# Identity products in TensorE's gaps, and more transfers for the first attention's loads, in an eight-layer kernel on eight cores

## The chip, the cores and the metric

The kernel runs on the 8 cores of one Trainium2 chip, four on each of two dies. Each core runs the same program on its share of the work, and the cores exchange nothing. The metric is the device time of the slowest core in microseconds; a run's time is the median of several executions. TensorE (PE) multiplies matrices, VectorE (DVE), ScalarE (ACT) and GpSimd (POOL) do the rest of the arithmetic, and SyncE (SP) issues transfers.

## The reference

`x` is 4 x 1024 x 128 in fp32. Eight residual layers follow one another, each on a normalised `x` (LayerNorm over the 128 features):

```
x = x + attn_a(ln(x))      # 16 heads, latent q and kv, rotary part, causal softmax over 1024
x = x + ffn(ln(x))         # silu(x Wg) * (x Wu), times Wd, hidden 384
x = x + attn_b(ln(x))      # 16 query heads, one shared key and value head, causal
x = x + ffn(ln(x))
x = x + scan(ln(x))        # h = lam_t * h + b_t, 32 states, then y = h Wc + u * Dp
x = x + moe(ln(x))         # rms norm, 16 experts, top 4, swiglu
x = x + delta(ln(x))       # gated delta rule: S = a(S - b (S k) k') + b v k', o = q S
x = x + moe(ln(x))
```

Matrix products are in fp32, but for those of the first attention's and second attention's scores, whose operands are bf16 in parts (the sum of three bf16 parts stands for one fp32 number).

## The kernel before

The program is a row of sixteen stages: `load`, then project, attend and out of the first attention, the MLP, project, attend and out of the second attention, the second MLP, the scan, the first experts, then project, invert, scan and out of the delta rule, and the last experts. `class Stage` opens the semaphores, SBUF and PSUM of one stage. Within a stage each engine has a queue of its own, written out by hand and tied to the others by semaphores. A stage ends when all five engines have come to its end (`all_engine_barrier`), so that nothing of the next one starts before the slowest engine is through, SP's issues of transfers included. Within an attend, 1024 queries are worked off in quads of heads and blocks of keys: PE makes scores, ACT takes exponentials, DVE masks and adds, PE sums the values.

Most stages end in a norm tail (`class NormTail`): DVE takes means and variances of the new rows of `X` (a half of 512 tokens at a time), ACT or DVE scales them, and PE turns them (`turn_half`, four 128x128 transposes through the identity `C["ident"]`) into `XnT`, which the next stage multiplies. While DVE and ACT work on a half, PE waits.

The first attention's operands go through DRAM. `project_a` makes the parts of queries and keys and stores them (SP and ACT issue); then `RotaryScratch.load` brings the stacked operands `Q` and `K` back, for a pass `it` (0 or 1) and a half of the tokens `g` (0 or 1) at a time, with bf16 parts in rows: nine combinations of parts times 8 rows, and nine times 4 for the rotary half. One load is six transfers on SP's queue: all 72 rows of `Q` at once, with a source that names the same 24 rows three times (`repeated`), three of `K` with 24 rows each that name 8 rows three times, one of 36 rows for the rotary queries, and one of 36 plain rows for the rotary keys. The first of these loads is issued at the end of `project_a`; the others by SP in `attend`, once the projection's stores have landed. In `attend`, `make_scores(0, 0, 0)` waits for the first load (`s_load[0]`), and from `i == FIRST_OWN` on for the second, `s_own`, whose rows are the core's own half; `make_scores(1, ...)` waits for the loads of the second pass (`s_load[1]`).

In the second attention (`attend_shared`) PE first makes rows of scores from which DVE takes maxima (21 `make_unit`s ahead of the steady part); it waits for `s_load[0]`, with 24-row loads of plain rows on SP. In `recurrence` an `output(t)` is two small products for each of eight token tiles. In `delta_scan` eight chunks follow one another, each a chain of products with a copy by ACT or DVE between them; `FIRST` is 4, and up to chunk 4 no queries are answered.

Of the kernel before, what the change touches and what calls it, by code (L numbers as in the profile page):

```python
# [45 lines left out]
class Stage:  # L46
# [30 lines left out]
    def block(self):  # L77
        return self.ctx.enter_context(self.nc.Block())

# [411 lines left out]
def load_x(nc, x_in, consts, X, XnT, C, s_tables, GWT, ints, RW, W, Vs):  # L491


    with Stage(nc, "load") as st:
# [3 lines left out]
        s_set = st.sem("set")  # L498
        RW.begin(st)
# [20 lines left out]
        @block.tensor  # L520
        def _(pe):
            pe.wait_ge(s_ident, 16)
            RW.turn_low(pe, C["ident"][:, :])
            tail.turn_half(pe, 0)
            RW.product(pe)
            tail.turn_half(pe, 1)
# [14 lines left out]
        def _(dve):  # L541
            dve.wait_ge(s_x[0], 16)
# [10 lines left out]
def gated_mlp(nc, name, X, XnT, C, GWT, ahead=None):  # L553
# [3 lines left out]
    with Stage(nc, name) as st:  # L557
# [28 lines left out]
        def _(pe):  # L586
# [31 lines left out]
            for b in range(NW):  # L618
                tail.turn_half(pe, b)

# [42 lines left out]
class RotaryScratch:  # L663
# [15 lines left out]
    def load(self, sp, Q, K, it, g, sem):  # L679

        heads = slice(it * 4, it * 4 + 4)

        def repeated(rows):
            return rows.rearrange("r h t -> r (h t)").rearrange("(o r) n -> o r n", o=1).to_broadcast([PARTS, rows.shape[0], 4 * WW])

        sp.dma_start(Q[0:QC, it, g, :, :], repeated(self.q[g].rearrange("b (d h) t -> (b d) h t", h=H)[:, heads, :])).then_inc(sem, 16)
        for a in range(PARTS):
            n = PARTS * DH  # L690
            sp.dma_start(K[a * n:(a + 1) * n, it, g, :, :],
                         repeated(self.k[g, a].rearrange("(d h) t -> d h t", h=H)[:, heads, :])).then_inc(sem, 16)
        sp.dma_start(Q[QC:QC + QR, it, g, :, :],
                     repeated(self.qr[g].rearrange("b (d h) t -> (b d) h t", h=H)[:, heads, :])).then_inc(sem, 16)
# [4 lines left out]
LOADS_A = 1 + PARTS + 2  # L699


def project_a(nc, name, XnT, C, s_tables, GWT, RW, scratch, parts, Vs, Q, K, s_sent, s_load):
# [3 lines left out]
    with Stage(nc, name) as st:  # L706
# [49 lines left out]
        def _(pe):  # L756
# [12 lines left out]
            pe.wait_ge(s_turned, 2 * NW)  # L769
            GWT.turn(pe, C["ident"][:, :])  # L770

# [65 lines left out]
def attend(nc, name, Vs, OT, C, scale, scratch, Q, K, s_sent, s_load):  # L837
# [3 lines left out]
    with Stage(nc, name) as st:  # L841
# [41 lines left out]
        def _(pe):  # L883
            def make_scores(it, u, i):
                n = NQ * u + i

                if i == 0:
                    pe.wait_ge(s_load[it], 16 * LOADS_A * (NW if it else 1))
                if it == 0 and i == FIRST_OWN:
                    pe.wait_ge(s_own, 16 * LOADS_A)  # L890
# [47 lines left out]

            make_scores(0, 0, 0)
# [69 lines left out]
def project_out(nc, name, X, XnT, OT, C, w_o, EX=None):  # L1009
# [3 lines left out]
    with Stage(nc, name) as st:  # L1013
# [29 lines left out]
        def _(pe):  # L1043
# [34 lines left out]
            for b in range(NW):  # L1078
                tail.turn_half(pe, b)

# [73 lines left out]
def project_b(nc, name, XnT, wide, parts, scratch, Vs, Q, K, s_sent, s_load):  # L1154


    with Stage(nc, name) as st:
# [4 lines left out]
        p_v = st.ps("p_v", [P, NW, TW, P])  # L1162
        s_q = st.sem("q")
# [484 lines left out]
def recurrence(nc, name, X, XnT, C, SW, gain, M, EX, gates):  # L1648


    with Stage(nc, name) as st:
# [42 lines left out]
        def _(pe):  # L1694
# [16 lines left out]
            for t in range(NT):  # L1711
                output(t)
# [1040 lines left out]
```

## Time and profile before

| | |
|---|---|
| time before, median of three runs | 615.18 us (614.07 to 618.06) |
| the profiled execution's own time | 613.26 us |
| its span (slowest core, core 0) | 611.2 us |
| spans of cores 0 to 7 | 611.2, 608.4, 611.0, 608.6, 610.1, 609.0, 605.1, 596.4 us |
| mean granted TensorE clock, cores 0 to 7 | 0.828, 0.824, 0.820, 0.824, 0.832, 0.824, 0.863, 0.863 |
| busy on core 0 | PE 500.4 us (82%), DVE 355.3, ACT 298.4, POOL 103.5 |

Times in the rows below are microseconds from the start of the span. "Idle before" is the time for which an engine had nothing to do ahead of an instruction, with what ended it. The granted clock is 1.00 at TensorE's full 2.4 GHz and 0.50 at 1.2 GHz. In fp32 a product is two PE records and a transpose is one. PE's busy time includes the pipelined latency of a product, and its ends are modelled. `SPq` is the queue of SP, where the time is that for which an issue occupies it.

### The profile page before, as it was taken

How to read it: one execution, taken by the hardware profiler on the slowest of the kernel's cores; microseconds unless marked ns; L12 is line 12 of the kernel's file. 1: busy time of each engine (PE TensorE's matmuls, PEld its weight loads, DVE VectorE, ACT ScalarE, POOL GpSimd, SP SyncE). 2: the span in 40 equal slices, each digit the busy share in tenths (PEclk: the TensorE clock that was granted, in tenths of full speed). 3: DMA queues.
4: the chain of work that ended last, by engine and by line, in shares of the span. 5: the costliest groups of instructions: out<-in, count | busy, mean ns of one | idle time of the engine just before them, and what ended most of it. 6: DMA issues, size and time to landing. Idle time of an engine off the chain costs nothing. (4 is left out here: it accounts for less than half of the span.)

```text
span 611.2 us, 9294 instructions; the slowest of 8 cores (596.4 to 611.2 us)
## 1 busy us (share of the span) xinstructions
PE 500.4 (82%) x3319; PEld 291.7 (48%) x3319; DVE 355.3 (58%) x857; ACT 298.4 (49%) x511; POOL 103.5 (17%) x124
## 2 busy tenths in 40 slices
PE   4603989998797299999998978798999758978796
PEld 2302443453453144434433363555677537966475
DVE  3802657784434288987885062565788746433486
ACT  3513768885434115446666863434235553533442
POOL 3340000000002100000000000011666544021165
PEclk9855778888687659979999996876999977977699
DMA  7432222100000532110000000001000000000000
GB/s 192 106 113 81 88 88 87 68 2 4 7 0 22 131 66 71 36 36 1 3 2 2 1 5 4 3 1 40 1 2 1 1 1 0 1 1 1 2 0 18
DMA packets 17325, 19.68 MB, mean 32 GB/s; under 512 B 3712, under 2 KB 15168, under 8 KB 17024
## 3 DMA queue, kind: packets, MB, share of 16 engines
q1 hardware_dynamic: 15824, 17.92, 10.4%
q10 hardware_dynamic: 1456, 1.16, 0.8%
q8 instruction: 27, 0.44, 0.3%
q14 instruction: 18, 0.15, 0.1%
HBM read 15.53 MB, written 3.31 MB: 31 GB/s over the span
## 5 line engine op out<-in xcount | busy, mean ns | idle before, releaser
L962 ACT ACTIVATE attn0s_Pr<-attn0s_scores 128x1024 f32<-128x1024 f32 x72 | 69.3, 1023 | 39.5 <-PE attn0s_scores L896 39.5
L1395 PE MATMUL attn2s_rows<-attn_K,attn_Q 72*128 72x512 bf16 (+3 forms) x192 | 58.7, 369 | 13.0 <-DMA attn_Q<-attn_q 11.4
L896 PE MATMUL attn0s_scores<-attn_Q,attn_K 108*128 108x128 bf16 (+3 forms) x288 | 46.5, 319 | 26.5 <-DMA attn_K<-attn_kr 26.5
L1478 ACT ACTIVATE attn2s_Pr<-attn2s_scores 128x1024 f32<-128x1024 f32 (+1 forms) x48 | 41.2, 884 | 52.1 <-PE attn2s_scores L1417 36.9
L1519 DVE TENSOR_REDUCE attn2s_near<-attn2s_rows 128x1 f32<-128x384 f32 (+3 forms) x88 | 51.9, 637 | 24.2 <-PE attn2s_rows L1401 23.3
L2004 POOL TENSOR_TENSOR X<-X,moe_part 128x512 f32<-128x512 f32 x44 | 55.9, 1269 | 48.0 <-DVE X L1958 30.4
L1844 PEld LDWEIGHTS moe_y<-experts_w2T,moe_glu 128*128 128x128 f32 x384 | 50.4, 193 | 22.1 <-issue 20.6
L1835 PE MATMUL moe_h<-XnT,experts_w1T 128*128 128x512 f32 x96 | 53.5, 650 | 4.3 <-PEq L59 4.3
L980 DVE TENSOR_SCALAR attn0s_Pr<-attn0s_Pr 128x1024 f32<-128x1024 f32 x56 | 38.5, 693 | 27.2 <-ACT attn0s_Pr L962 26.8
L1904 ACT ACTIVATE moe_glu<-moe_limited 128x512 f32<-128x512 f32 x48 | 30.2, 630 | 46.2 <-DVE moe_limited L1928 46.2
L1844 PE MATMUL moe_y<-experts_w2T,moe_glu 128*128 128x128 f32 x384 | 50.8, 277 | 0.0
L896 PEld LDWEIGHTS attn0s_scores<-attn_Q,attn_K 108*128 108x128 bf16 x288 | 23.6, 112 | 56.2 <-DMA attn_K<-attn_kr 28.5
L1928 DVE TENSOR_SCALAR moe_limited<-moe_h,experts_b 128x512 f32<-128x512 f32 x48 | 35.9, 749 | 16.1 <-PE moe_h L1835 15.9
L1519 DVE TENSOR_REDUCE attn2s_far<-attn2s_rows 128x1 f32<-128x512 f32 x64 | 40.5, 683 | 6.1 <-PE attn2s_rows L1395 6.1
L1478 ACT ACTIVATE attn2s_Pr<-attn2s_scores,c_tables 128x1024 f32<-128x1024 f32 x32 | 33.8, 1111 | 17.0 <-PE attn2s_scores L1422 16.8
L1438 PE MATMUL attn2s_summed<-attn2s_Pr,attn_V 128*32 128x128 f32 (+3 forms) x576 | 40.1, 394 | 0.0
L1395 PEld LDWEIGHTS attn2s_rows<-attn_K,attn_Q 72*128 72x128 bf16 x192 | 17.8, 106 | 45.1 <-DVE attn2s_near L1519 12.9
L1938 DVE TENSOR_TENSOR moe_part<-moe_y,routes 128x512 f32<-128x512 f32 x48 | 33.1, 689 | 6.0 <-PE moe_y L1844 1.4
L1422 PE MATMUL attn2s_scores<-attn_Q,attn_K 75*128 75x512 bf16 (+3 forms) x160 | 35.1, 323 | 1.3 <-ACT attn2s_Pr L1478 1.1
L978 DVE SCALAR_TENSOR_TENSOR attn0s_Pr<-attn0s_Pr,c_tables 128x1024 f32<-128x1024 f32 x16 | 18.9, 1223 | 26.1 <-ACT attn0s_Pr L962 26.1
L135 POOL TENSOR_SCALAR scan_t_gcol<-scan_t_gcol 128x1 f32<-128x1 f32 x1 | 0.2, 233 | 196.9 <-DMA scan_t_gcol<-in_L_ffn_scale_dram 196.9
L1191 POOL MEMSET attn_K<- 75x1024 bf16 x1 | 0.9, 947 | 150.5 <-POOLq L59 150.5
(371 smaller groups left out, 865.2 us busy)
## 6 DMA issues: line engine op xcount, KB each, us to landing
attn_Q<-attn_q SPq DMA_DIRECT2D x8, 288.0 KB
attn_K<-attn_k SPq DMA_DIRECT2D x24, 96.0 KB
attn_Q<-attn_q SPq DMA_DIRECT2D x6, 384.0 KB
experts_raw<-in_L_ffn_mlp_w_dram SPq DMA_DIRECT2D x4, 512.0 KB
attn_Q<-attn_qr SPq DMA_DIRECT2D x8, 144.0 KB
attn_K<-attn_kr SPq DMA_DIRECT2D x8, 144.0 KB
c_tables<-const_tables_dram SPq DMA_DIRECT2D x1, 897.5 KB, 10.1
attn0w_tab<-const_turn_dram SPq DMA_DIRECT2D x1, 896.0 KB, 7.5
```

Of the source, the lines that this page charges most:

```text
L896: mm = pe.matmul(scores[:, half(n, j // 2), j % 2, at:at + w], K[:, it, kb // TW, j, kb % TW * P:(kb % TW + 1) * P], Q[:, it, q0 // WW, j, ...
L962: act.activation(Pr[:, n % NPR, 2 * h:2 * h + 2, :], scores[:, half(n, h), :, :], ACT.Exp, scale=scale).then_inc(s_exp, 1)
L980: dve.tensor_scalar(w, w, lo, hi, ALU.max, ALU.min).then_inc(s_clip, 1)
L1395: mm = pe.matmul(bank[:, at:at + n], Q[0:QC, half, it, j, qb % TW * P:(qb % TW + 1) * P], K[0:QC, k0:k0 + n], start=(at == 0), stop=not di ...
L1422: mm = pe.matmul(scores[:, h, j % 2, at:at + w], K[:, kb * P:(kb + 1) * P], Q[:, half, it, j, q0 % WW:q0 % WW + w], start=True, stop=True)
L1438: mm = pe.matmul(summed[32 * j:32 * j + 32, q0 % WW:q0 % WW + w], Vs[:, kb, :], pr, start=(first and m == 0), stop=True, skip_group_check= ...
L1478: act.activation(Pr[:, slot(n), 2 * h:2 * h + 2, 0:w], scores[:, h, :, 0:w], ACT.Exp, bias=C["far"][:, 1:2] if unseen else 0.0, scale=scal ...
L1519: dve.reduce_max(dst, src, AX_X).then_inc(s_read, 1)
L1835: pe.matmul(h[:, n % 2, :], EX.w1T[:, e, :], XnT[:, groups[g] * WW:(groups[g] + 1) * WW], start=True, stop=True).then_inc(s_h, 1)
L1844: mm = pe.matmul(y[:, n % RINW, i, :], glu[:, n % RINW, i * P:(i + 1) * P], EX.w2T[:, e, :], start=True, stop=True)
L1928: dve.tensor_scalar(limited[:, n % RINW, :], h[:, n % 2, :], EX.b1[:, n % E:n % E + 1], LIMIT, ALU.add, ALU.min).then_inc(s_lim, 1)
L2004: pool.tensor_tensor(xt, xt, part[:, n % RINW, :, :], ALU.add).then_inc(s_sum, 1)
```

## The change

A function `stream` issues `n` products of the identity with itself, 128x128 in fp32, into a PSUM bank that nobody reads (a spare one, or one that is free just then). It does so at the places below, 256 products in all:

- `load`: 11 products of zeros as soon as a memset is done, then 2, one behind each turn, and 4 more at the end;
- norm tails: 3 to 4 ahead of each `turn_half`, 5 at the end of the stage (both MLPs, both `project_out`s), 2, 3 and 8 in `recurrence`, 8 and 5 in the first experts' stage (behind a new wait for the last sum), 8 and 8 in `delta_out`;
- `project_a`: 12 ahead of `GWT.turn` and 9 behind it; `attend`: 12 ahead of the first scores and 5 ahead of the wait for `s_own`;
- `project_b`: 10 at the end; `attend_shared`: 28 ahead of the wait for the loads, one behind each unit of rows until the steady part;
- `recurrence`: one behind each `output`; `delta_project`: 18 ahead of the wait for `s_fin`, 5 at the end;
- `delta_scan`: two in each of the first five chunks, 5 at the end.

And `RotaryScratch.load` issues plain rows only: for each part three transfers of 8 rows, one of 24 and one of 12, and the 36 plain rows as before: 16 transfers in the place of 6, with the same bytes. `s_load[0]`'s wait now stands ahead of `make_scores`, behind the 12 products.

```diff
+def stream(pe, C, spare, n):
+    for _ in range(n):
+        pe.matmul(spare, C["ident"][:, :], C["ident"][:, :], start=True, stop=True, skip_group_check=True)
...
             for b in range(NW):
+                stream(pe, C, up[:, 0, 0:P], 3)
                 tail.turn_half(pe, b)
+            stream(pe, C, up[:, 0, 0:P], 5)
...
-        def repeated(rows):
-            return rows.rearrange("r h t -> r (h t)").rearrange("(o r) n -> o r n", o=1).to_broadcast([PARTS, rows.shape[0], 4 * WW])
-        sp.dma_start(Q[0:QC, it, g, :, :], repeated(self.q[g].rearrange("b (d h) t -> (b d) h t", h=H)[:, heads, :])).then_inc(sem, 16)
+        straight = self.q[g].rearrange("b (d h) t -> (b d) h t", h=H)[:, heads, :]
+        turned = self.qr[g].rearrange("b (d h) t -> (b d) h t", h=H)[:, heads, :]
+        n, r = PARTS * DH, PARTS * DR
         for a in range(PARTS):
-            n = PARTS * DH
-            sp.dma_start(K[a * n:(a + 1) * n, it, g, :, :],
-                         repeated(self.k[g, a].rearrange("(d h) t -> d h t", h=H)[:, heads, :])).then_inc(sem, 16)
-        sp.dma_start(Q[QC:QC + QR, it, g, :, :],
-                     repeated(self.qr[g].rearrange("b (d h) t -> (b d) h t", h=H)[:, heads, :])).then_inc(sem, 16)
+            sp.dma_start(Q[a * n:(a + 1) * n, it, g, :, :], straight).then_inc(sem, 16)
+            for b in range(PARTS):
+                at = a * n + b * DH
+                sp.dma_start(K[at:at + DH, it, g, :, :],
+                             self.k[g, a].rearrange("(d h) t -> d h t", h=H)[:, heads, :]).then_inc(sem, 16)
+            sp.dma_start(Q[QC + a * r:QC + (a + 1) * r, it, g, :, :], turned).then_inc(sem, 16)
         sp.dma_start(K[QC:QC + QR, it, g, :, :], self.kr[g].rearrange("a (r j) t -> (a r) j t", j=4)).then_inc(sem, 16)
...
-LOADS_A = 1 + PARTS + 2
+LOADS_A = 2 * PARTS + PAIRS + 1
...
             pe.wait_ge(s_turned, 2 * NW)
+            stream(pe, C, p_t[:, 1, 1, 0:P], 12)
             GWT.turn(pe, C["ident"][:, :])
+            stream(pe, C, p_t[:, 1, 1, 0:P], 9)
...
-                if i == 0:
-                    pe.wait_ge(s_load[it], 16 * LOADS_A * (NW if it else 1))
+                if i == 0 and it:
+                    pe.wait_ge(s_load[it], 16 * LOADS_A * NW)
                 if it == 0 and i == FIRST_OWN:
+                    stream(pe, C, summed[:, 0, 0:P], 5)
                     pe.wait_ge(s_own, 16 * LOADS_A)
...
+            stream(pe, C, summed[:, 0, 0:P], 12)
+            pe.wait_ge(s_load[0], 16 * LOADS_A)
             make_scores(0, 0, 0)
...
+            stream(pe, C, scores[:, 0, 0, 0:P], 28)
             pe.wait_ge(s_load[0], 16 * LOADS_B)
...
-            made = units_up_to(units_by(0))
+            while made < units_by(0):
+                made = units_up_to(made + 1)
+                stream(pe, C, scores[:, 0, 0, 0:P], 1)
...
             if tail:
+                pe.wait_ge(s_sum, N)
+                stream(pe, C, y[:, 0, 0, :], 8)
                 tail.turn_half(pe, 1)
+                stream(pe, C, y[:, 0, 0, :], 5)
...
                 if c > FIRST:
                     query(c - 1)
+                else:
+                    stream(pe, C, spare, 1)
                 pe.wait_ge(s_u, c + 1)
```

Three places show what stands in the queues. The first is TensorE from the end of `project_a` (`attn0p`) into the first `attend` (`attn0s`), before:

```order
L766 MATMUL attn0p_p_v<-attn0w_wide,XnT 128x128 x4
L348 MATMUL attn0p_p_t<-c_ident,gate_wide 128x128 x9
L57 UNCONDITIONAL_BRANCH
L882 UNCONDITIONAL_BRANCH
L896 MATMUL attn0s_scores<-attn_Q,attn_K 128x128 x16
L896 MATMUL attn0s_scores<-attn_Q,attn_K 128x384
```

and with the change, where L84 is the product in `stream`:

```order
L783 MATMUL attn0p_p_v<-attn0w_wide,XnT 128x128 x4
L84 MATMUL attn0p_p_t<-c_ident 128x128 x12
L354 MATMUL attn0p_p_t<-c_ident,gate_wide 128x128 x9
L84 MATMUL attn0p_p_t<-c_ident 128x128 x9
L57 UNCONDITIONAL_BRANCH
L901 UNCONDITIONAL_BRANCH
L84 MATMUL attn0s_summed<-c_ident 128x128 x12
L916 MATMUL attn0s_scores<-attn_Q,attn_K 128x128 x16
L916 MATMUL attn0s_scores<-attn_Q,attn_K 128x384
L916 MATMUL attn0s_scores<-attn_Q,attn_K 128x128
```

The products stand on both sides of `GWT.turn` and, in the next stage, ahead of the first scores and their wait.

The second place is SP's queue of the first load, issued within `project_a`, before:

```order
L688 DMA attn_Q<-attn_q 72x1x2048
L691 DMA attn_K<-attn_k 24x1x2048 x3
L693 DMA attn_Q<-attn_qr 36x1x2048
L695 DMA attn_K<-attn_kr 36x2048
L57 UNCONDITIONAL_BRANCH
L867 UNCONDITIONAL_BRANCH
```

and with the change:

```order
L706 DMA attn_Q<-attn_q 24x2048
L709 DMA attn_K<-attn_k 8x2048 x3
L711 DMA attn_Q<-attn_qr 12x2048
L706 DMA attn_Q<-attn_q 24x2048
L709 DMA attn_K<-attn_k 8x2048 x3
L711 DMA attn_Q<-attn_qr 12x2048
L706 DMA attn_Q<-attn_q 24x2048
L709 DMA attn_K<-attn_k 8x2048 x3
L711 DMA attn_Q<-attn_qr 12x2048
L712 DMA attn_K<-attn_kr 36x2048
L57 UNCONDITIONAL_BRANCH
```

Six transfers have become sixteen, all ahead of SP's end of the stage (the branch).

The third place is TensorE at the start of `delta_scan` (`delta6r`), two chunks, before:

```order
L2440 MATMUL delta6r_p_u<-delta_V,XnT 128x128
L2445 MATMUL delta6r_p_u<-delta6r_ST,delta_WT 128x128
L2458 MATMUL delta6r_p_st<-delta6r_U,delta6r_kd 128x128
L2440 MATMUL delta6r_p_u<-delta_V,XnT 128x128
L2445 MATMUL delta6r_p_u<-delta6r_ST,delta_WT 128x128
L2458 MATMUL delta6r_p_st<-delta6r_U,delta6r_kd 128x128
```

and with the change:

```order
L2480 MATMUL delta6r_p_u<-delta_V,XnT 128x128
L2485 MATMUL delta6r_p_u<-delta6r_ST,delta_WT 128x128
L84 MATMUL delta6r_spare<-c_ident 128x128
L2500 MATMUL delta6r_p_st<-delta6r_U,delta6r_kd 128x128
L84 MATMUL delta6r_spare<-c_ident 128x128
L2480 MATMUL delta6r_p_u<-delta_V,XnT 128x128
L2485 MATMUL delta6r_p_u<-delta6r_ST,delta_WT 128x128
L84 MATMUL delta6r_spare<-c_ident 128x128
L2500 MATMUL delta6r_p_st<-delta6r_U,delta6r_kd 128x128
L84 MATMUL delta6r_spare<-c_ident 128x128
```

One product now stands ahead of the `p_st` pair, which waits for ACT's `U`, and one behind it.

## Rows read from the trace of the kernel before

**Rows 1.** The page, 2: TensorE's granted clock in 40 slices of 15.3 us, tenths

```profile
PEclk9855778888687659979999996876999977977699
```

**Rows 2.** Windows: stretch, length, busy us by engine, clock, DMA share, GB/s

```profile
161.10:167.90 6.80, 5.13 (x9) 2.12 (x9) 0.06 (x1) 2.82 (x7) 0.00 (x0) 0.50 0.05 11
188.40:195.20 6.80, 5.36 (x11) 1.73 (x11) 0.69 (x1) 2.31 (x8) 1.31 (x3) 0.50 0.06 19
202.20:229.40 27.20, 18.30 (x74) 8.48 (x74) 15.27 (x35) 3.33 (x3) 0.00 (x0) 0.50 0.43 97
266.90:273.70 6.80, 6.80 (x36) 2.22 (x29) 4.39 (x8) 2.67 (x5) 0.00 (x0) 0.50 0.28 79
365.90:376.10 10.20, 8.17 (x16) 3.67 (x16) 2.08 (x9) 4.59 (x13) 0.00 (x0) 0.50 0.03 5
393.20:400.00 6.80, 5.36 (x9) 1.34 (x10) 1.29 (x2) 2.99 (x7) 0.32 (x2) 0.50 0.05 9
406.90:423.90 17.00, 13.80 (x40) 9.08 (x41) 8.99 (x57) 8.72 (x20) 3.60 (x8) 0.50 0.11 29
488.80:495.60 6.80, 5.60 (x14) 3.73 (x14) 2.03 (x5) 3.10 (x8) 1.99 (x4) 0.50 0.01 2
502.40:512.70 10.30, 7.06 (x33) 6.90 (x34) 3.98 (x7) 4.38 (x15) 4.35 (x7) 0.50 0.00 0
543.40:557.10 13.70, 12.11 (x46) 10.24 (x47) 4.03 (x13) 4.29 (x15) 2.71 (x5) 0.50 0.00 1
563.90:577.50 13.60, 9.12 (x28) 5.84 (x27) 5.15 (x28) 7.64 (x16) 2.04 (x6) 0.50 0.01 1
```

**Rows 3.** Timeline of PE, first attention: start, us, instruction [idle before <- releaser]

```profile
45.44 3.59 PE L896 MATMUL attn0s_scores<-attn_Q,attn_K 108*128 108x128 bf16 x24 [13.82 <-DMA attn_K<-attn_kr]
58.93 1.89 PE L896 MATMUL attn0s_scores<-attn_Q,attn_K 108*128 108x256 bf16 x8 [9.90 <-DMA attn_K<-attn_kr]
...
79.37 1.89 PE L896 MATMUL attn0s_scores<-attn_Q,attn_K 108*128 108x128 bf16 x16 [2.77 <-DMA attn_K<-attn_kr]
```

**Rows 4.** Windows of core 0: stores and load, load alone, second attention's loads

```profile
28.00:33.90 5.90, 2.42 (x9) 1.64 (x9) 2.69 (x6) 2.41 (x8) 1.80 (x2) 0.50 0.84 188
36.00:44.00 8.00, 0.00 (x0) 0.00 (x0) 0.00 (x0) 0.00 (x0) 4.25 (x3) 0.50 0.19 76
206.00:210.00 4.00, 0.00 (x0) 0.00 (x0) 0.00 (x0) 0.00 (x0) 0.00 (x0) 0.50 0.71 173
```

**Rows 5.** Timeline: SP's issues of the loads, and the next stage's first instruction

```profile
28.27 0.88 SPq L688 DMA_DIRECT2D attn_Q<-attn_q  x1
...
32.11 0.60 SPq L695 DMA_DIRECT2D attn_K<-attn_kr  x1
33.99 1.28 ACT L951 ACT_TABLE_LOAD   x1 [1.86 <-PEq L59]
...
211.32 1.12 SPq L1252 DMA_DIRECT2D attn_Q<-attn_q  x3
```

**Rows 6.** Timeline of PE: first products of the first projection

```profile
13.19 3.73 PE L760 MATMUL attn0p_p_t<-XnT,attn0w_wturn 128*112 128x512 f32 x4 [1.19 <-PEq L59]
```

**Rows 7.** Timeline of PE: four 128x128 records cold, eight at full clock

```profile
510.53 1.06 PE L2290 MATMUL delta6i_bankA<-delta6i_kbT,delta6i_kT 128*128 128x128 f32 x4
...
578.37 1.05 PE L1844 MATMUL moe_y<-experts_w2T,moe_glu 128*128 128x128 f32 x8
```

**Rows 8.** Transfers issued from 28 to 60 us: KB, us to landing

```profile
attn_k<-attn_parts ACTq DMA_DIRECT2D x1, 384.0 KB, 15.0
```

**Rows 9.** The line of the MLPs' second product: count, ns min/median/max

```profile
L593 PE MATMUL mlp_up<-XnT,gate_weights x24: 592/698/1061, 165.3 to 384.8; 128*128 128x512 f32 x24
```

**Rows 10.** Timeline of PE, delta scan: one pair at full clock, one cold

```profile
541.77 0.49 PE L2458 MATMUL delta6r_p_st<-delta6r_U,delta6r_kd 128*128 128x128 f32 x2 [0.35 <-ACT delta6r_U L2492]
...
543.49 0.80 PE L2458 MATMUL delta6r_p_st<-delta6r_U,delta6r_kd 128*128 128x128 f32 x2 [0.35 <-ACT delta6r_U L2492]
```

**Rows 11.** Window of core 0: the first experts' stage

```profile
416.00:488.00 72.00, 64.77 (x354) 46.01 (x354) 56.70 (x123) 30.73 (x56) 38.08 (x30) 0.94 0.04 9
```

More of the change, by code:

```diff
@@ L498, in load_x @@
         s_set = st.sem("set")
+        s_blank = st.sem("blank")
+        blank = st.sb("blank", [P, P])
+        spare = st.ps("spare", [P, WW])[:, 0:P]
         RW.begin(st)
@@ L521, in _ @@
         def _(pe):
+            pe.wait_ge(s_blank, 1)
+            stream(pe, {"ident": blank}, spare, 11)
             pe.wait_ge(s_ident, 16)
             RW.turn_low(pe, C["ident"][:, :])
-            tail.turn_half(pe, 0)
+            stream(pe, C, spare, 2)
+            for t in range(TW):
+                tail.turn(pe, t)
+                stream(pe, C, spare, 1)
             RW.product(pe)
-            tail.turn_half(pe, 1)
+            for t in range(TW, NT):
+                tail.turn(pe, t)
+                stream(pe, C, spare, 1)
+            stream(pe, C, spare, 4)
         @block.scalar
@@ L1078, in _ @@
             for b in range(NW):
+                stream(pe, C, p_h[:, 0, 0, :], 4 - b)
                 tail.turn_half(pe, b)
+            stream(pe, C, p_h[:, 0, 0, :], 5)
         @block.scalar
@@ L1212, in _ @@
                 mm.then_inc(s_v, 1)
+            stream(pe, C, spare, 10)
         @block.scalar
@@ L1712, in _ @@
                 output(t)
+            stream(pe, C, banks[:, 4, 0:P], 3)
             tail.turn_half(pe, 0)
@@ L1715, in _ @@
             gates.score(pe, 0)
+            stream(pe, C, p_w[:, P:2 * P], 2)
             tail.turn_half(pe, 1)
             gates.score(pe, 1)
+            stream(pe, C, p_w[:, P:2 * P], 8)
         @block.scalar
@@ L2114, in _ @@
                     mm.then_inc(s_all, 1)
+            stream(pe, C, spare, 18)
             pe.wait_ge(s_fin, 3)
@@ L2118, in _ @@
             mm.then_inc(s_sum, 1)
+            stream(pe, C, spare, 5)
         @block.scalar
@@ L2466, in _ @@
                     answer(c - 1)
+                else:
+                    stream(pe, C, spare, 1)
             query(NCH - 1)
             answer(NCH - 1)
+            stream(pe, C, spare, 5)
         @block.scalar
@@ L2572, in _ @@
                 pe.matmul(y[:, i % 2, :], gT[:, i, :], wo[:, :], start=True, stop=True).then_inc(s_y, 1)
+            stream(pe, C, spare, 8)
             tail.turn_half(pe, 0)
             gates.score(pe, 0)
+            stream(pe, C, spare, 8)
         @block.scalar
```

11 lines of the change are left out of this document (9 added, 2 removed).

## The prediction

> **What bounds the kernel now.** I read the page's slices first: TensorE's granted clock moves between 5 and 9 tenths of full speed all through the span [rows 1]. Then I cut core 0's span at the places where it changes. Outside the first attention there are eleven stretches at 0.50, that is 1.2 GHz instead of 2.4: together 126 us, with PE busy for 97 of them [rows 2]. Ten of the eleven begin with little PE work: a stage's norm tail, its closing barrier, or a wait for loads. PE then does the next stage's first products slowly, and the clock comes back only behind a run of dense work. Third, the PE timeline of the first attention. It has three waits for the loaded operands: 13.82, 9.90 and 2.77 us [rows 3], 26.5 us in which nothing is computed. Last, the DMA columns beside the first wait: a share of 0.19 at 76 GB/s, which is three of sixteen engines, while the second attention's loads of plain rows run at 0.71 and 173 GB/s [rows 4]. So two things bind here: a few slow transfers at the start, and a clock that falls in the gaps.
>
> **The split loads.** Each load had 6 transfers and gets 16; there are 8 such loads, all issued by SP. The nearest rows for the price of an issue are these: three 24-row transfers of the second attention cost SP 1.12 us, 0.37 each, and the six old ones ran from 28.27 to 32.71, 0.74 each [rows 5]. I take 0.47, nearer to the plain form since the new ones are plain: 16 x 0.47 = 7.5 us, with ends 5.9 and 11.8. The next stage's first instruction starts at 33.99, 1.28 us behind SP's last issue: SP holds back the projection's end [rows 5]. A warm clock in the projection brings the stores, and with them the first issue, forward by about half of its first four cold products, 3.73 / 2 = 1.85 us [rows 6], to 26.4. Then SP is done at 33.9 and the next stage starts at 35.2, 1.2 us later than now. The first load shares the engines with the stores, which run at a share of 0.84 and 188 GB/s [rows 4]; its 0.86 MB (288 + 3 x 96 + 144 + 144 KB) are there at 36 or so, and PE's first wait is gone. In its place stand 12 new identity products. Four records take 1.06 us cold, as long as eight warm ones, 1.05 [rows 7]; without the latency of the last one that is about 0.22 and 0.11 a record, and a product has two: 0.44 cold, 0.22 warm. Twelve cold ones take 5.3 us, to 40.5. The first scores need 3.6 [rows 3], to 44.1, then five more products, to about 46. The core's own load, the second, waits for the projection's stores to land: the last took 15.0 us beside the repeated load [rows 8]. Stores and first load together are 2.0 MB, through at about 37 at 188 GB/s; the own load is then issued from 37 to 44.5 and lands at about 46.5. So its scores begin near 46.5 and not at 58.93 [rows 3]: -12.4. The third wait, 2.77 us, goes if the later loads are as fast, and with it part of the cold products behind it, 1.3 us. Sum **-16.5 us**, with ends -6.4 (0.74 an issue: the next stage from 39.5, own load at about 52.5, third wait left) and -20.
>
> At this place a rule of the Trainium skill bears on the size: DMA: Bandwidth & Descriptors, section "Why a DMA increments its semaphore by 16 and not by 1", says that a transfer runs on the largest number of engines up to 16 that divides the slowest dimension of both sides. The row's 0.19 agrees with it for the repeated sources, whose slowest dimension is 3; by it the new 24- and 12-row transfers would use 12 engines and the 8-row ones 8.
>
> **The clock, stretch by stretch.** I take PE's busy time of [rows 2] times what a faster clock takes off. A 128x512 product lasts 592 ns at full clock, 698 at 0.81 and 1061 at 0.50 [rows 9]: dense work saves 0.44 of its cold time, or 0.34 where the clock only comes to 0.81. The delta scan's pair of short products lasts 0.49 us warm and 0.80 cold [rows 10], 0.39 less; since ACT and DVE stand between such products, I use 0.35 for mixtures. By stretch:
> 161.1, the first MLP's first products (4.5 of 5.13 us), to 0.81: -1.5. 188.4, second projection: 5.36 x 0.35 = -1.9. 202.2, the second attention's start: at most 18.30 x 0.35 = 6.4, but DVE is busy beside it for 15.27 and works on the rows that PE makes, so between 0 and -6.4; I take -3.0, the middle. The 28 products there stand in a gap of 8 us that ends when the loads land; they need 6.2 us warm, and cold 12.3, which would be +4. 266.9 has no new product near it: 0. 365.9: 6.1 us of dense work x 0.44 = -2.7. 393.2: 5.36 x 0.44 = -2.3. 406.9: the recurrence's last 7 us x 0.35 = -2.5, less a product behind each of eight outputs (8 x 0.22 = 1.8, since PE is what bounds these) and the products at the end, 0.7; and the experts' first 6 us x 0.44 = -2.6. 488.8: 5.60 x 0.35 = -2.0. 502.4: 7.06 x 0.35 = -2.5. 543.4, the delta scan: 12.11 x 0.35 = -4.2; its 10 products lie in waits such as the 0.35 us for ACT [rows 10], which hold a warm one and not a cold one (0.1 each, +0.2 for the few that are cold). 563.9: 9.12 x 0.35 = -3.2, less 0.4 for products. Sum -25.3. The products at the end of six other stages run past the work that ended these: 5 x 0.22 to 0.27, less what lies beside ACT's last copies, 0.3 to 0.6 each, +2.6 in all. Those of the load stage lie under its DMA: 0, or some 0.4 at its end. The new wait in the experts' stage is for a sum that the tail behind it needs anyway, and nothing else is queued there: 0.
>
> That leaves -22.7 if the clock stays up everywhere. I don't believe all of it: the time is that of the slowest of eight cores, the clock falls at 266.9 with PE busy all the time, and a core that keeps its clock in one tail may lose it in another. I take three quarters, **-17**, with ends -8 and -24.
>
> **The sum.** The profiled execution took 613.26 us (span 611.2): 613.26 - 16.5 - 17 = 579.8. The median of the runs shown, 615.18, lies 1.9 above it, so I predict 581 for a median.
>
> **The rivals.** *Streams that don't hold the clock.* The identity products may be too few, or the clock may fall anyway, as it does at 266.9 [rows 2]. Then the loads alone give -16.5, and the products cost what they cost cold: twice 2.6 at the ends and 3.5 at the outputs, less what lies in gaps, some +6: 613.26 - 16.5 + 6 + 1.9 = about 605. Against it: each rise of the clock stands behind dense work, and the gaps to be filled are of a few us. *Loads that stay slow.* At 0.74 us an issue, -6.4 there and -17 from the clock: about 592. For it: the repeated ones took that; against it: the plain ones didn't [rows 5].
>
> *Slower than before: the 0.81 clock spreads.* Between the third and the twelfth slice the clock stands near 0.8 wherever it isn't cold, and comes to 1.00 only behind them [rows 1]. A denser PE on all cores could hold 0.81 to the end. Price: products last 698 ns instead of 592 [rows 9], 18%. On PE's 64.8 us in the experts' stage [rows 11] and some 30 in the last one that is +17, on the second MLP's 19 us +3.4, on half of the steady second attention (102 us) +9, and on the delta stages some +7: +36.5. Against it stand -16.5 and, with clocks that rise only to 0.81, -13: +7, so about 622. It decides from the point on which 0.81 holds for more than four fifths of the time behind 188 us. Against it: the experts' stage has 65 us of PE work without it, at 0.94 on average with its cold start [rows 11]. The Trainium skill's page TensorE: Matmul & The Clock Gate has in part 1 a note on a peak-current limiter, by which a die goes to 13/16 of its clock while three or more of its cores run dense matmuls; that would be this rival. The first attention's rows agree with it, the experts' stage doesn't.
>
> **How the numbers follow.** The forecast has 0.62, streams without effect 0.14 (605), slow loads 0.14 (592), 0.81 spreading 0.10 (from 600, where it holds for half of that time, to 622). The range 567 to 605 takes in the forecast's ends (615.2 less 20 and 24 is 571, and a little less where the second attention gives all it can) and the two rivals on its side. About 1%, 6 us, is what a measurement of this kernel tells from no change: faster 0.88, same 0.06, slower 0.06.
>
> **What would show it.** Right: SP's last issue of the projection near 34 us, PE's waits for operand loads under 3 us in all, a DMA share over 0.5 in the loads, PEclk at 1.00 or 0.81 where rows 2 have 0.50, above all where the second MLP, both experts' stages, the inversion and the delta scan begin. Wrong: identity products at 0.44 us each between a wait and the work it holds back, a wait for the own load over 5 us, or 0.81 in the experts' stages. A time over 605 would mean that the clock part gave nothing; one under 567, that the first waits weren't all that the loads cost.

## The result, and the profile after

| | before | changed |
|---|---|---|
| median | 615.32 us (614.07 to 618.06, 4 runs) | 582.11 us (578.53 to 584.82, 4 runs) |
| ratio, 95% interval | | 0.9447 (0.9384 to 0.951) |
| profiled execution | 613.26 us | 583.14 us |
| PE's waits for operand loads in the first attention, core 0 | 26.5 us | 1.0 us |
| the same, over the eight cores | 24.5 to 32.8 us | 1.0 to 4.0 us |

The changed kernel is 33.2 us faster, 5.5% by the ratio. In the later runs most executions of every kernel, the one before included, took longer on some cores at a lower mean clock, and most of the profiled ones show 0.81 there for tens of microseconds, so the experiments are compared below by stages over the cores that show no 0.81 in them (the undisturbed ones), and the medians of their whole times aren't used.

The cores' list of the changed kernel: span and mean clock. Before, core 0 had 0.828.

```profile
core 0: 571.1 us, clock 0.954
core 1: 581.2 us, clock 0.936
core 2: 564.3 us, clock 0.963
```

The spread between cores stays, 564 to 581 us, but it has another source than before, as will be seen.

The page's row of the clock, which answers to [rows 1] (slices of 14.5 us, core 1):

```profile
PEclk9969799989999889999999999659989997999988
```

Where [rows 1] swings between 5 and 9 all along, the clock now stays at 8 or 9 from the sixth to the twenty-fifth slice. Then come a 6 and a 5, in the scan, a 7 in the delta rule, and eights in both experts' stages.

The timeline of PE in the first attention, core 0, answers to [rows 3] (start, us, instruction, idle before):

```profile
36.59 5.03 PE L84 MATMUL attn0s_summed<-c_ident 128*128 128x128 f32 x24 [4.68 <-PEq L59]
41.46 1.49 PE L916 MATMUL attn0s_scores<-attn_Q,attn_K 108*128 108x128 bf16 x20
...
46.08 1.05 PE L916 MATMUL attn0s_scores<-attn_Q,attn_K 108*128 108x256 bf16 x8 [1.05 <-DMA attn_K<-attn_kr]
```

SP's issues of the first load and the first of the own load, with [rows 5] as their counterpart:

```profile
27.61 0.36 SPq L706 DMA_DIRECT2D attn_Q<-attn_q  x1
28.00 2.06 SPq L709 DMA_DIRECT2D attn_K<-attn_k  x3
...
34.95 0.36 SPq L712 DMA_DIRECT2D attn_K<-attn_kr  x1
36.55 0.29 SPq L706 DMA_DIRECT2D attn_Q<-attn_q  x1
36.88 0.97 SPq L709 DMA_DIRECT2D attn_K<-attn_k  x3
```

And the DMA share while they run (windows of core 0, columns as in [rows 2]), which answers to [rows 4]:

```profile
28.00:36.00 8.00, 3.23 (x27) 2.80 (x25) 1.65 (x5) 1.24 (x3) 0.75 (x1) 0.89 0.92 199
36.50:42.50 6.00, 5.91 (x41) 5.88 (x42) 0.00 (x0) 1.81 (x3) 5.82 (x4) 0.62 0.68 154
```

The sixteen issues take 27.61 to 35.31, 7.70 us or 0.48 each. The share is 0.92 and 0.68, no longer 0.19; the first of these windows has the projection's stores in it as well, which with the old load came to 0.84, so 0.68 is the one to set beside 0.19. The 12 products stand where PE waited for 13.82 us, and the own scores begin at 46.08 instead of 58.93, with 1.05 us of waiting left. The third wait is gone on core 0; on cores 1, 3 and 5 2.3 to 2.6 us of it remain.

The scan is where the changed kernel loses. Four rows of PE on core 0 and four on core 2: the wait ahead of the outputs, two outputs' second product, and the next stage's first product.

```profile
356.79 0.29 PE L1738 MATMUL scan_p_w<-c_ident,scan_b1raw 16*128 16x16 f32 x1 [2.29 <-DMA experts_gb<-in_L_ffn_gate_b_dram]
...
362.19 0.80 PE L1729 MATMUL scan_y<-scan4w_diag,XnT 128*128 128x128 f32 x2
...
364.07 0.80 PE L1729 MATMUL scan_y<-scan4w_diag,XnT 128*128 128x128 f32 x2
...
382.99 1.10 PE L1868 MATMUL moe_h<-XnT,experts_w1T 128*128 128x512 f32 x2 [0.92 <-PEq L59]
```

```profile
356.97 0.29 PE L1738 MATMUL scan_p_w<-c_ident,scan_b1raw 16*128 16x16 f32 x1 [0.73 <-DMA experts_gb<-in_L_ffn_gate_b_dram]
...
362.84 0.49 PE L1729 MATMUL scan_y<-scan4w_diag,XnT 128*128 128x128 f32 x2
...
363.89 0.49 PE L1729 MATMUL scan_y<-scan4w_diag,XnT 128*128 128x128 f32 x2
...
373.75 2.64 PE L1868 MATMUL moe_h<-XnT,experts_w1T 128*128 128x512 f32 x5 [0.92 <-PEq L59]
```

An output takes 1.88 us on core 0 (362.19 to 364.07) and 1.05 on core 2. On core 0 the clock fell to 0.50 in the second output, at 358.5, and stood there until the next stage, although PE had had no idle time since 356.79:

```profile
365.90:376.00 10.10, 10.10 (x41) 8.89 (x41) 5.64 (x37) 3.15 (x10) 3.37 (x8) 0.50 0.00 0
```

Four cores (0, 1, 4, 6) lost it so, with 28 to 32 us for the scan; the other four need 21 to 23. Before, every core needed 22.1 to 22.6.

Last, the 0.81 clock. Before, core 0 had it in the first attention; now it stands in the experts' stage, in two pieces (windows of core 0):

```profile
417.40:426.30 8.90, 8.90 (x46) 6.48 (x45) 6.22 (x9) 2.52 (x4) 5.71 (x5) 0.81 0.00 1
431.40:441.90 10.50, 10.50 (x51) 7.47 (x51) 8.95 (x21) 7.22 (x13) 6.48 (x6) 0.81 0.01 2
```

### The profile page after: what moved, and what is told of

Read it like the earlier page. It is cut to its first block and busy times, and to the rows that moved or that the text cites. A ratio compares the mean times of both kernels' runs of the same rounds, so it can differ in the third digit from the quotient of the medians.

```text
span 581.2 us, 10395 instructions; the slowest of 8 cores (564.3 to 581.2 us)
## 1 busy us (share of the span) xinstructions
PE 524.0 (90%) x3831; PEld 342.8 (59%) x3831; DVE 353.2 (61%) x858; ACT 297.5 (51%) x511; POOL 103.5 (18%) x124
## 3 DMA queue, kind: packets, MB, share of 16 engines
q1 hardware_dynamic: 16856, 17.93, 12.1%
## 5 line engine op out<-in xcount | busy, mean ns | idle before, releaser
L984 ACT ACTIVATE attn0s_Pr<-attn0s_scores 128x1024 f32<-128x1024 f32 x72 | 69.3, 1024 | 12.6 <-PE attn0s_scores L916 11.7
L1877 PEld LDWEIGHTS moe_y<-experts_w2T,moe_glu 128*128 128x128 f32 x384 | 52.8, 201 | 23.2 <-issue 21.0
L1421 PE MATMUL attn2s_rows<-attn_K,attn_Q 72*128 72x512 bf16 (+3 forms) x192 | 53.9, 338 | 1.7 <-DVE attn2s_far L1548 0.8
L1877 PE MATMUL moe_y<-experts_w2T,moe_glu 128*128 128x128 f32 x384 | 53.2, 285 | 0.0
L1002 DVE TENSOR_SCALAR attn0s_Pr<-attn0s_Pr 128x1024 f32<-128x1024 f32 x56 | 38.0, 692 | 11.3 <-ACT attn0s_Pr L984 11.2
L916 PE MATMUL attn0s_scores<-attn_Q,attn_K 108*128 108x128 bf16 (+3 forms) x288 | 39.4, 283 | 3.9 <-DMA attn_K<-attn_kr 3.6
L916 PEld LDWEIGHTS attn0s_scores<-attn_Q,attn_K 108*128 108x128 bf16 x288 | 20.7, 102 | 28.1 <-ACT attn0s_Pr L984 14.1
L1421 PEld LDWEIGHTS attn2s_rows<-attn_K,attn_Q 72*128 72x128 bf16 x192 | 16.9, 100 | 27.7 <-DVE attn2s_far L1548 10.7
L1448 PEld LDWEIGHTS attn2s_scores<-attn_Q,attn_K 75*128 75x128 bf16 x160 | 13.5, 99 | 17.6 <-ACT attn2s_Pr L1507 6.8
```

Of the source, the lines that this page charges most:

```text
L916: mm = pe.matmul(scores[:, half(n, j // 2), j % 2, at:at + w], K[:, it, kb // TW, j, kb % TW * P:(kb % TW + 1) * P], Q[:, it, q0 // WW, j, ...
L984: act.activation(Pr[:, n % NPR, 2 * h:2 * h + 2, :], scores[:, half(n, h), :, :], ACT.Exp, scale=scale).then_inc(s_exp, 1)
L1002: dve.tensor_scalar(w, w, lo, hi, ALU.max, ALU.min).then_inc(s_clip, 1)
L1421: mm = pe.matmul(bank[:, at:at + n], Q[0:QC, half, it, j, qb % TW * P:(qb % TW + 1) * P], K[0:QC, k0:k0 + n], start=(at == 0), stop=not di ...
L1448: mm = pe.matmul(scores[:, h, j % 2, at:at + w], K[:, kb * P:(kb + 1) * P], Q[:, half, it, j, q0 % WW:q0 % WW + w], start=True, stop=True)
L1877: mm = pe.matmul(y[:, n % RINW, i, :], glu[:, n % RINW, i * P:(i + 1) * P], EX.w2T[:, e, :], start=True, stop=True)
```

## The experiments

The table sets out stage lengths in us, from one stage's closing barrier to the next in the traces: the median over those cores whose clock shows less than 1 us of 0.81 in that stage (* where no core was free of it, over all). Some medians rest on few cores: from the first projection to the first MLP the kernel before has two free ones (6 and 7), and the changed kernel's first projection has two. "Loads" and "products" are the first two experiments, "again" is the changed kernel in another execution, "no ends" the sixth.

| stage | before | loads | products | changed | again | no ends |
|---|---|---|---|---|---|---|
| load | 13.3 | 13.4 | 14.2 | 13.9 | 13.8 | 12.7 |
| first project, attend | 129.6 | 108.5 | 127.7 | 105.9 | 107.6 | 106.5 |
| first out | 16.1 | 15.5 | 15.7 | 16.2 | 16.7 | 14.9 |
| first MLP | 25.2 | 24.6 | 23.3 | 23.3 | 23.3 | 22.5 |
| second project | 11.4 | 11.1 | 9.4 | 9.4 | 9.4 | 12.1 |
| second attend | 151.0 | 150.3 | 147.5 | 145.6 | 146.5 | 149.1 |
| second out | 16.1 | 16.1 | 16.8 | 16.8 | 16.8 | 16.0 |
| second MLP | 24.0 | 24.3 | 23.0 | 23.0 | 23.0 | 22.2 |
| scan | 22.4 | 22.4 | 28.0 | 25.2 | 25.2 | 20.5 |
| first experts | 72.1 | 72.3 | 70.4 | 73.6* | 70.5 | 71.7 |
| delta, four stages | 84.0 | 84.1 | 79.6 | 78.1 | 78.4 | 77.3 |
| last experts | 38.4 | 38.4 | 35.7 | 37.5* | 36.5 | 38.3 |
| sum | 603.6 | 580.9 | 591.3 | 568.3 | 567.5 | 563.7 |

**The loads alone.** The kernel before with the new transfers and no product:

```diff
-LOADS_A = 1 + PARTS + 2
+LOADS_A = 2 * PARTS + PAIRS + 1
```

(and `RotaryScratch.load` as in the change).

> The kernel before with the 16-transfer loads alone, no identity product. Theory of the prediction (each part adds): the own scores begin some 12 us earlier and the third wait goes, the 0.81 clock of the first attention stays: 615 - 16.5 = about 599, first attention about 98 us long on core 0. Rival, from the trace of the changed kernel, where the first attention ran at 1.00: the clock there follows from the shorter waits, not from the products; then another 13 us go in the first attention and 3 in the first MLP: about 583, and the products would be worth nothing in all.

Four executions took 589.0 to 599.5 us; the shortest is 19 to 20 us below the three shortest of the kernel before beside it (608.0 to 609.2). The undisturbed stages sum to 580.9, 22.7 less than before, with 4.0 us more for the projection and 25.1 less for the attention. PE's waits on core 0:

```profile
43.01 3.60 PE L893 MATMUL attn0s_scores<-attn_Q,attn_K 108*128 108x128 bf16 x24 [11.15 <-DMA attn_K<-attn_kr]
48.72 1.89 PE L893 MATMUL attn0s_scores<-attn_Q,attn_K 108*128 108x256 bf16 x8 [2.11 <-DMA attn_K<-attn_kr]
```

The second wait falls from 9.90 to 2.11 us, and there is no third. The first is only a little shorter, 11.15 us for 13.82: the new first load lands by 43.01, not long before the old one (45.44). In the kernel before, the waits on the two undisturbed cores were longer than on core 0 (cores 6 and 7: us in all, times, the longest):

```profile
PE attn0s_scores L896 <- DMA attn_K<-attn_kr: 32.8, 5, 13.7
```

```profile
PE attn0s_scores L896 <- DMA attn_K<-attn_kr: 29.0, 4, 12.9
```

With the loads alone the eight cores have 11.3 to 13.9 us of them. No core shows 0.81 in the first attention. But cores 2 and 3 have it later, in the experts' stage, where core 1 has 1.00 (windows of core 3 and of core 1):

```profile
405.00:459.00 54.00, 54.00 (x257) 38.59 (x256) 37.95 (x62) 21.14 (x36) 31.54 (x26) 0.81 0.00 1
```

```profile
405.00:452.00 47.00, 47.00 (x277) 34.65 (x276) 39.00 (x63) 21.13 (x37) 32.89 (x26) 1.00 0.00 1
```

So neither theory's place for the 0.81 clock holds: no product is in this kernel, and it stands where the kernel before had 1.00. The rival was near in the size of what the loads give (583); that the products would then be worth nothing is tried next.

**The products alone.** The changed kernel with the six old transfers:

```diff
-LOADS_A = 2 * PARTS + PAIRS + 1
+LOADS_A = 1 + PARTS + 2
```

> The changed kernel with the six old transfers per load: only the identity products are left. Theory: the loads are worth 16.5 us, so 582 + 16.5 = about 599, with waits of some 13 and 10 us for the loads back in the first attention. Rival (the 0.81 clock of the first attention goes away only where the loads are split, since the waits open it): 0.81 is back from about 24 to 184 us and costs another 16: about 613, no better than before.

The two shortest of six executions took 601.7 and 602.1 us, 0.9881 of before (0.9838 to 0.9923), which is less than 2%. The waits are back, the first two shorter with the products in front of them, the third longer (5.21 us for 2.77):

```profile
44.63 3.59 PE L919 MATMUL attn0s_scores<-attn_Q,attn_K 108*128 108x128 bf16 x24 [6.85 <-DMA attn_K<-attn_kr]
...
56.90 1.89 PE L919 MATMUL attn0s_scores<-attn_Q,attn_K 108*128 108x256 bf16 x8 [6.72 <-DMA attn_K<-attn_kr]
...
77.45 1.89 PE L919 MATMUL attn0s_scores<-attn_Q,attn_K 108*128 108x128 bf16 x16 [5.21 <-DMA attn_K<-attn_kr]
```

The stages sum to 591.3: 12.3 less than before. The parts add: 22.7 + 12.3 = 35.0, and the changed kernel has 35.3 less (36.1 in its second execution). Only the stages show this; by the shortest whole times the loads are worth 20 us and the products 7. The scan takes 28.0 us here, 5.6 more than before: it is the products that lengthen it.

**The scan: three runs.** Without the product behind each output; then with eight in the wait ahead of the outputs instead; then with both.

```diff
-                stream(pe, C, banks[:, 4, 0:P], 1)
```

> The changed kernel without the one product behind each output of the scan. In the changed kernel the scan takes 21 to 23 us on four cores and 28 to 32 on the four whose clock falls to 0.50 in the outputs. Theory: the clock falls through the wait ahead of the outputs, and the products only lengthen the cold chain, 0.43 each: cold cores 3 to 4 us shorter (24 to 28 us), warm ones up to 1.8 shorter, the median some 2 to 4 us lower, 578 to 580. Rival: the products hold the clock on the cores where it stays; without them all eight fall, and the time is 582 or more.

```diff
-                stream(pe, C, banks[:, 4, 0:P], 1)
...
+            stream(pe, C, banks[:, 4, 0:P], 8)
             pe.wait_ge(s_e, 64)
```

> As the run before, and 8 products in the scan's wait for the experts' small tables, ahead of the outputs, where the slowest cores of the changed kernel had PE idle for 0.7 to 2.3 us. Theory: the fall in the scan starts from that wait, so it doesn't come: the scan takes 20 to 22 us on all cores and the median falls by some 6 to 9 us, to 573 to 576. Rival: the fall comes from the outputs themselves (products of 32 rows with waits between), whatever stands ahead: the scan still takes 25 us or more on some cores and the time is that of the run before, or 1.8 us more where the products stand on the path.

```diff
+            stream(pe, C, banks[:, 4, 0:P], 8)
             pe.wait_ge(s_e, 64)
```

> The changed kernel and 8 more products in the scan's wait ahead of the outputs; the product behind each output stays. In the two runs before, without products behind the outputs, the clock fell 1.7 us (nothing in the wait) and 4.6 us (8 products in it) behind the first output, with PE busy without a gap. Theory: the outputs themselves, pairs of short products that are bound by their weight loads, don't hold the clock, and what stands in and ahead of them only delays the fall; with both fillings it comes latest: the scan takes 21 to 23 us on most cores instead of 21 to 32. Rival: the chance of each core's phase decides, and the fall comes on half of the cores as before, with 27 us or more there.

PE's rows on core 0 at the fall, first without anything, then with the eight products:

```profile
377.51 0.46 PE L1728 MATMUL scan_y<-scan4w_wide,scan_states 32*128 32x128 f32 x2
...
379.15 0.74 PE L1728 MATMUL scan_y<-scan4w_wide,scan_states 32*128 32x128 f32 x2
379.82 0.80 PE L1729 MATMUL scan_y<-scan4w_diag,XnT 128*128 128x128 f32 x2
```

```profile
375.32 0.46 PE L1728 MATMUL scan_y<-scan4w_wide,scan_states 32*128 32x128 f32 x2
...
379.87 0.74 PE L1729 MATMUL scan_y<-scan4w_diag,XnT 128*128 128x128 f32 x2
380.54 0.79 PE L1728 MATMUL scan_y<-scan4w_wide,scan_states 32*128 32x128 f32 x2
```

The clock falls 1.7 and 4.6 us behind the first output, and PE has no idle time between. Over the cores, the clock's records say when it fell within the outputs, counted from the first:

| kernel | cores with a fall | us behind the first output | all outputs, us | scan, us |
|---|---|---|---|---|
| before | 8 of 8 | 4.7 to 5.5 | 7.6 to 8.1 | 22.1 to 22.6 |
| changed | 4 of 8 | 1.4 to 2.6 | 8.3, or 12.6 to 13.5 | 21.1 to 32.1 |
| changed, again | 5 of 8 | 1.9 to 4.5 | 8.3, or 12.2 to 13.1 | 21.1 to 29.8 |
| products alone (same scan) | 6 of 8 | 0.7 to 2.1 | 8.3, or 13.0 to 14.0 | 21.1 to 31.3 |
| keys in 24 rows (same scan, run below) | 3 of 8 | 2.0 to 2.3 | 8.3, or 12.8 to 13.0 | 21.1 to 27.7 |
| no product behind outputs | 7 of 8, one cold already | 1.7 to 2.5 | 9.8 to 11.6 | 22.9 to 29.9 |
| eight ahead, none behind | 8 of 8 | 3.0 to 6.0 | 7.1 to 9.4 | 22.7 to 27.1 |
| eight ahead, and behind | none | | 8.3 | 22.3 to 23.9 |

So of the theory of the first run only the price held, and its rival held: without the product behind each output the clock is down on every core. The outputs alone don't hold it. The product helps to hold it, but where the clock falls all the same, the products lengthen the cold chain (1.88 us an output, not 1.45). Eight products in the wait only delay the fall. Both together avoid it in the outputs of all cores in this execution, as the theory of the third run had it; yet a scan that is warm all through takes 22.3 us, no less than before, since the products themselves cost what the clock gives back. Why the outputs don't hold the clock no run shows: their weight loads, which that theory names as their bound, are busy for 3.14 of 4.40 us ahead of the fall in the run with the eight products.

**The products at the stage ends.** Removed in ten places of the code, which are the ends of twelve stages:

```diff
-            stream(pe, C, up[:, 0, 0:P], 5)
...
-            stream(pe, C, p_w[:, P:2 * P], 8)
```

> The changed kernel without the products behind the last work of each stage (4 to 10 of them in eleven stages); those ahead of the turns and in the waits stay. Theory: the end products carry the clock across the barrier of some 1 us, and cost 0.3 to 0.6 us each: without them most of the cold starts come back (MLP, experts, second projection), each stage that follows gets 1 to 3 us longer, and the undisturbed cores come to about 575 to 580 instead of 568. Rival: the products ahead of the turns do the work, the end products only lengthen the stages: 2 to 5 us less than the changed kernel.

In the profiled execution, 571.85 us, no core had 0.81. The rival had the size right, 2 to 5 us less, but neither theory held as stated. Against the second execution of the changed kernel, the second projection is cold again, 12.1 us for 9.4, and the second attention loses 2.6, the last experts 1.8 and the first 1.2. But load, both outs and both MLPs are 0.8 to 1.8 shorter, more than the 0.3 to 0.6 that I had expected, and the scan takes 20.5 us, with no fall in the outputs on any core. Sum 563.7 against 567.5, 3.8 less.

**The same kernel again.** No edit.

> The changed kernel once more, beside the others of this call. Theory: stage lengths of cores whose clock never shows 0.81 are those of the first profile within 1 us, but for the scan (21 to 32 us, by whether the clock falls in the outputs); where the 0.81 clock stands differs from one execution to another, and with it the time. Rival: the 0.81 clock belongs to the kernel: it stands in the two experts' stages again, for 4 to 15 us each, and nowhere else.

The stages are within 1 us of the first profile but for the first attention (84.9 for 82.9), the scan and the experts, which had 0.81 there. Now that clock stood on cores 0 and 1 alone, for some 28 us about the second MLP and for 99 us from the first experts' stage on; that stage took 81.8 us there and 70.5 on core 4. The windows of that stage on core 0 and of nearly the same stretch on core 4:

```profile
388.70:470.50 81.80, 78.44 (x383) 56.95 (x383) 55.89 (x116) 31.48 (x58) 38.08 (x30) 0.81 0.03 8
```

```profile
389.00:470.00 81.00, 74.29 (x443) 55.52 (x441) 59.68 (x123) 37.08 (x76) 44.41 (x40) 1.00 0.02 4
```

Its executions took 575.2 to 632.0 us. The theory that the 0.81 clock differs from one execution to another held.

**The keys in 24 rows.** Three transfers with a threefold source for the keys of a load; queries plain.

```diff
-            for b in range(PARTS):
-                at = a * n + b * DH
-                sp.dma_start(K[at:at + DH, it, g, :, :], ...)
+            sp.dma_start(K[a * n:(a + 1) * n, it, g, :, :], ...to_broadcast([PARTS, DH, 4 * WW]))
```

> The changed kernel with the keys of each load in three 24-row transfers with a threefold source, as before the change; queries stay plain: 10 transfers a load instead of 16. Theory (the threefold source is what makes a transfer slow): the keys again run on three engines, 0.29 MB a load, and the first attention's waits grow by 2 to 6 us in all, while SP ends the projection some 2.5 us earlier: the two stages together within 3 us of the changed kernel. Rival (the queries were the slow part, 0.43 of the 0.86 MB, and the keys hide beside them): projection and attend together get 2 to 4 us shorter, so this is the better split.

```profile
PE attn0s_scores L915 <- DMA attn_K<-attn_kr: 6.2, 2, 4.5
```

The theory held: 6.2 us of waits against 1.0, the projection 1.0 to 1.3 us shorter (2.5 was expected) and the attention 2.3 to 4.3 longer (87.2 for 84.9 and 82.9). Nine 8-row transfers are the better choice, by 1 to 3 us.

**Two shorter versions.** The first keeps end products only behind the first MLP, the second projection and the delta output; the second takes away only the five behind the second MLP.

```diff
+            if name == "mlp1":
+                stream(pe, C, up[:, 0, 0:P], 5)
```

> The changed kernel without the products at the ends of eight stages; they stay behind the first MLP (5), the second projection (10) and the delta output (8), since in the run without any end products the second projection (+2.6 us) and the last experts (+2.6) had their cold starts back, while load, both attention outputs, the MLPs and the scan were 0.6 to 1.8 us shorter. Theory: end products pay where the next stage is bound by PE from its first product, and cost elsewhere: undisturbed cores at about 559 us by the sum of stages (563.7 less 2.6 less 2.6 plus 0.8), some 9 below the changed kernel. Rival: the clock that is kept at one place is lost at the next, and the sum stays at 563 to 565.

> The changed kernel without the five products behind the second MLP, nothing else. The scan lost its clock in the outputs on four of eight cores in the changed kernel (and on five of eight in its repetition), on none without end products. Theory: the five products set where the fall comes, so without them the scan takes 21 to 23 us on seven or eight cores. Rival: they have no part in it (the other missing end products, further ahead, shifted it), and three to five cores still take 27 to 32 us.

The first sums to 561.5, from two cores only in some stages, since six ran at 0.81 for long: inconclusive between its two theories. Neither has a fall in the outputs on any core. The second's scan takes 21.1 to 22.7 us on all eight: the five products behind the second MLP, a stage ahead, had a part in the fall, as its theory had it. The three kernels without these five have no fall in the outputs on any of 24 cores, one execution each; the four executions with them and the same scan have it on 18 of 32. Why stays open; in this trace the clock of five cores had been down some 5 us ahead of the first output and was back 1.5 to 1.8 us ahead of it, and on cores 1, 4 and 5 it stayed up through the outputs. By the sum of the stages this kernel comes to 562.5 us, 5 less than the changed kernel's 567.5, with 3.2 of that in the scan. In the same trace the 0.81 clock stood on core 0 through most of the second attention, and not on core 2 (windows of that stage on either):

```profile
171.40:331.10 159.70, 153.85 (x1186) 73.90 (x1186) 101.55 (x200) 79.44 (x89) 0.00 (x0) 0.85 0.12 29
```

```profile
168.30:315.00 146.70, 137.99 (x1189) 67.81 (x1188) 100.35 (x203) 79.79 (x90) 0.00 (x0) 0.98 0.12 31
```

That is 13 us for one stage of one core. By the stages, then, the versions without the five products ahead of the scan are 4 to 7 us better than the changed kernel (561.5 to 563.7 for 567.5 and 568.3); their whole times, 571.9 to 619.1 us, are too far apart to confirm it.

## Why the prediction was right or wrong

The forecast was 581, and 582.11 was measured; its terms were further off than that, and that they cancelled is luck.

- **The issues: right. The first load: right in the time, wrong in the reason.** 0.48 us an issue for 0.47; the next stage started at 36.6 and not 35.2, since the load stage is 0.7 us longer and the first issue came at 27.6 and not at 26.4; the own scores began at 46.08 for 46.5. The step that failed is that the first load's data "are there at 36 or so, and PE's first wait is gone". With the loads alone PE still waited for 11.15 us, until 43.01; on cores 4 and 6 of the changed kernel it waited for 0.43 and 1.10 us more behind the 12 products, until 41.4 and 41.2. So the first load lands at 41 to 43, and the products don't replace the wait: they stand in it and cost little.
- **The loads, -16.5: too small.** The loads alone gave -22.7, 21.1 of it in the first projection and attention. The mis-sized terms are "The third wait, 2.77 us" and "part of the cold products behind it, 1.3 us". The 2.77 was read on core 0, which worked at 0.81 there, as did all six cores with a third wait of only 1.7 to 2.8 us; on the undisturbed cores 6 and 7 the waits from the third on were 8.3 and 6.0 us (there are four passes, not two, and the later ones can wait too). The waits in all fell there from 30.9 us (the mean of the two) to 13.1 (the median of the eight cores with the loads alone), some 18 of the 21 us. The clock is the smaller part: the stage stood at 0.50 for 35 us before and for 14 with the new loads, but PE was busy for only 14.7 and 7.5 of these, and its busy time in the whole stage fell by some 3 us. The slow-load rival (-6.4) was wrong.
- **The clock by stretches: the sign mostly right, the sizes mixed.** On undisturbed cores: second projection -2.0 (I had -1.9), first MLP -1.9 (-1.2 with its end), second attention -5.4 (-3.0, within 0 to -6.4), second out +0.6 (+0.5), first experts -1.7 (-2.0). The delta output and the last experts come to -2.0 in the second execution (-2.8). Too large were the delta scan, -2.4 for -4.0, the inversion, -1.5 for -2.5, the delta projection, -1.2 for -2.0, and the second MLP, -1.0 for -2.4 (on core 0, on which I read it, 25.4 to 23.0, as forecast). In the delta stages the term that failed is the 0.35 of PE's busy time for mixtures; that ACT and DVE set part of the pace there is likely, but no run tried it.
- **The scan: wrong in sign.** The step that failed is "the recurrence's last 7 us x 0.35 = -2.5, less a product behind each of eight outputs (8 x 0.22 = 1.8 ...)". It takes for granted that a clock that is up stays up while PE is busy. Measured: +2.8 us in the median (25.2 for 22.4) and +9.5 on core 0, which stood at 0.50 from 358.5 to 382.4. Before, the clock rose at 400.0, 1.4 us ahead of the first output ([rows 2]: the stretch from 393.2 ends there), and fell again behind six of the eight, so that the chain was warm for most of its length.
- **Three quarters of -22.7, -17: too large.** The products are worth 12.3 us alone, and 12.6 to 13.4 beside the loads. The scan's miss, 5.1 us against the -2.3 of the forecast, is more than the difference.
- **The end products, +2.6: too small.** Without them load, outs and MLPs are together 5.3 us shorter than in the second execution.
- **The 0.81 clock: not in the sum, and it should have been a term of its own.** Core 0 of the profile before held it for much of the first attention. As a rival it was tied to a denser PE. The traces show it in the kernel before, with the loads alone and with the products, at other places each time. A whole stage at 0.81 costs what that rival took for it, or less: 81.8 for 70.5 us in the experts' stage, 16% (18% was taken), 159.7 for 146.7 in the second attention, 9% (half of 18% was taken). What starts it was not settled. The prediction named 0.81 in the experts' stages as a sign that it was wrong; the sign came, for 15 to 26 us a core in the first of them, a stage 3 us longer than without it (73.6 for 70.5).

So the time came out as forecast because the loads gave 6 us more and the products 4 to 5 less. Of the Trainium skill, the rule on engines (DMA: Bandwidth & Descriptors, "Why a DMA increments its semaphore by 16 and not by 1") agrees with the share of 0.68 behind the change, and with the keys' threefold source as the slow one. The Trainium skill's note on the current limiter (TensorE: Matmul & The Clock Gate, part 1) agrees that a dense stage may run at 0.81. It speaks of a whole die for as long as the load lasts; here, with the loads alone, cores 2 and 3 had it in the first experts' stage and cores 0 and 1 of the same die had not: core 1 stood at 1.00 in a dense stretch in which core 3 had 0.81.

## What to carry to other kernels

A transfer whose source repeats a few rows was better issued here as several plain ones, even at nearly three times the count; it is worth trying where the issuing engine has the time and the DMA share beside a wait is low. Filling TensorE's gaps with idle products pays ahead of dense work that is bound by TensorE. It must be priced stage by stage: four or five products at a stage's end cost 0.8 to 1.8 us there, and a warm start can end just where the work that follows can't hold the clock. Where a die's clock can fall by other causes, compare stage by stage on cores that are free of it, since the slowest core's time hides what an edit did. The same goes for a wait: on the cores that their clock slowed the waits for the loads were shorter (24.5 to 26.6 us) than on the two others (29.0 and 32.8).

## What was not expected of the hardware

- TensorE's clock fell to 0.50 and stayed there for 24 us while PE had no idle time (core 0 of the changed kernel, from 358.5), in a row of pairs of short products (32- and 128-row fp32, 128 columns) and what follows them; without a product between, it fell on every core.
- The 0.81 clock can stand on two neighbouring cores (2 and 3 with the loads alone, 0 and 1 in the second execution of the changed kernel) while the others of the die run at 1.00, in pieces of up to 160 us; it cost 9 and 16% in the two stages compared.
- Three plain transfers of 8 rows cost SP 0.97 us, and the same three took 2.06 us while the projection's stores were under way (36.88 and 28.00 on core 0).
